# Cross-attention and quantised FFN on one core: first batch's weight preparation, k norm, inverse roots, probability buffers and weight loads rearranged

### Which function is being tuned?

```python
# x (4, 512, 512), ctx (4, 512, 512); q_w, k_w, ki_w, v_w, vi_w (512, 2048), o_w (2048, 512)
# 16 heads of 128; the first 257 rows of ctx are image keys, the other 255 are text keys
def attention(x, context, ...):
    q = rms_norm(x @ q_w + q_b, nq_s).reshape(B, S, H, D)          # norm over all 2048 columns
    k_txt = rms_norm(txt_ctx @ k_w + k_b, nkt_s).reshape(B, -1, H, D)
    k_img = rms_norm(img_ctx @ ki_w + ki_b, nki_s).reshape(B, -1, H, D)
    out = sdpa(q, k_txt, txt_ctx @ v_w + v_b) + sdpa(q, k_img, img_ctx @ vi_w + vi_b)
    return out.reshape(B, S, INNER) @ o_w + o_b
x = x + attention(layernorm(x), ctx, ...)
x = x + ffn(layernorm(x), w1, w2, w3)       # ternary weights, activations rounded to 8 bits
```

### What does the change do?

In the first head the square sum becomes the statistic of every chunk (the k and ki chunks had maxima by VectorE), statistics are reduced in eleven smaller groups, fourteen of the 24 high halves go from ScalarE to GpSimd, the chunks come in another order, and the constants of the last image key and of the bias (`bias_and_key_parts`) are made in the q part. The inverse roots of the layernorm of x and of the q and k norms are made by GpSimd with a power of -0.5. The k norm works on four columns per partition, is put on diagonals and spread by a product with ones, and its steps stand between the reads of the first three v tiles. Exponentials and probabilities have six buffers each (eight and four before). SyncE issues the weight loads of the core, half of them as half chunks; ScalarE issued them before. In the later heads the load of (WKI, 1) stands ahead of the large transpose, and the store after it stands behind the loads of (WK, 2) and (WKI, 2). From the second batch on ScalarE's head waits for the last product with v and no longer for the last low probabilities, and the bias is added to x tile by tile among the key tiles.

```diff
+        ring = sb("ring", [P, 12, 512], F32)
...
+        RING = 6
+        def exps(n):
+            return ring[:, n % RING, :]
+        def probs(n):
+            return ring[:, RING + n % RING, :].bitcast(F16)
...
+        POOL_HIGH = [(WKI, 0), (WKI, 1), (WV, 2), (WVI, 2), (WKI, 2), (WV, 3), (WVI, 3), (WKI, 3), (WO, 0), (WO, 1),
+                     (WV, 0), (WVI, 0), (WO, 2), (WO, 3)]
+        ACT_HIGH = [(WQ, 0), (WQ, 1), (WQ, 2), (WQ, 3), (WK, 0), (WK, 1), (WK, 2), (WK, 3), (WV, 1), (WVI, 1)]
...
# SyncE, head of the later batches
                 load(WK, 1)
+                sp.wait_ge(s_qk, 32 * b + 16)
+                load(WKI, 1)
                 sp.wait_ge(s_tern, 2 * b)
                 sp.dma_start_transpose(f_turned.rearrange("p (m r) -> p m r", r=P), f_tern).then_inc(s_ttr, 16)
-                sp.wait_ge(s_qk, 32 * b + 16)
-                load(WKI, 1)
-                sp.wait_ge(s_ttr, 16 * b)
-                sp.dma_start(ffn_t[w, :, :], f_turned).then_inc(s_tst, 16)
                 sp.wait_ge(s_qk, 32 * b + 20)
                 load(WK, 2)
                 load(WKI, 2)
+                sp.wait_ge(s_ttr, 16 * b)
+                sp.dma_start(ffn_t[w, :, :], f_turned).then_inc(s_tst, 16)
...
# SyncE, core
+            def weights(b, u):
+                if u == 0:
...
+                    sp.wait_ge(s_v, 16 * b + 4)
+                    load(WV, 2)
+                    load(WVI, 2)
...
+                for u0, w0, c0, w1, c1 in ((5, WV, 3, WVI, 3), (12, WO, 0, WO, 1), (28, WO, 2, WO, 3)):
+                    if u0 <= u < u0 + 2:
+                        load_half(w0, c0, u - u0)
+                    if u0 + 2 <= u < u0 + 4:
+                        load_half(w1, c1, u - u0 - 2)
...
+                    weights(b, u)
...
-                    sp.dma_start_transpose(pt[:, h % 2, :, i * P:(i + 1) * P], p16[:, n % 4, :])\
+                    sp.dma_start_transpose(pt[:, h % 2, :, i * P:(i + 1) * P], probs(n))\
...
# GpSimd
+            def split_high(w, c):
+                col = split_wait(pool, w, c)
+                pool.tensor_scalar(split_target(made(w, c) - 1, 0), source(w, c)[0], sw[:, col:col + 1], None,
+                                   ALU.mult).then_inc(s_wph, 1)
+            def layernorm_root(b):
+                pool.wait_ge(s_lvar, b + 1)
+                pool.tensor_tensor(lnr[:, 1, :], lnag[:, :, 1], minus_half[:, :], ALU.pow).then_inc(s_sql, 1)
+            def norm_root(r, count):
+                pool.wait_ge(s_ssr, count)
+                pool.tensor_tensor(r[:, 1, :], r[:, 0, :], minus_half[:, :], ALU.pow).then_inc(s_sqn, 1)
...
# ScalarE, core: the loads leave it
-                    weights(b, s)
...
# VectorE: the k norm
+            def k_norm_sum(b):
+                dve.wait_ge(s_ssq, 2 * b + 2)
+                dve.tensor_scalar(rk[:, 0, :], bank[4][:, 0:NT], 1.0 / INNER, EPS_RMS, ALU.mult, ALU.add)\
+                   .then_inc(s_ssr, 1)
             def k_norm(b):
-                dve.wait_ge(s_ssq, 2 * b + 2)
-                dve.tensor_scalar(rtmp[:, 0, :], bank[4], 1.0 / INNER, EPS_RMS, ALU.mult, ALU.add).then_inc(s_ssr, 1)
                 dve.wait_ge(s_sqn, 2 * b + 2)
-                step(dve.reciprocal(rkb, rtmp[:, 1, :]))
-                step(dve.tensor_tensor(rtmp[:, 2, :], rkb, rkb, ALU.mult))
...
+                newton(rk)
+                for t in range(NT):
+                    ins = dve.tensor_scalar(diag[:, t * P:(t + 1) * P], ident[:, :], rk[:, 3, t:t + 1], None, ALU.mult)
+                ins.then_inc(s_kdg, 1)
+            def k_norm_rows(b):
+                dve.wait_ge(s_kbc, b + 1)
                 for (c0, c1), col in zip(GROUPS, (14, 13)):
+                    ins = dve.tensor_scalar(rkb[:, c0:c1], bank[4][:, c0:c1], sc[:, col:col + 1], None, ALU.mult)
...
             def core(b):
-                for job in JOBS[1][:EARLY_JOBS]:
-                    job_read(b, job)
+                k_norm_sum(b)
+                job_read(b, JOBS[1][0])
+                k_norm(b)
+                job_read(b, JOBS[1][1])
+                k_norm_rows(b)
+                job_read(b, JOBS[1][2])
...
-                        wait(dve, s_plo, n - 7)
+                        wait(dve, s_plo, n - RING + 1)
...
# TensorE
-                pe.matmul(bank[4], ones[:, :], acc_k[:, :], start=True, stop=True).then_inc(s_ssq, 1)
+                for t in range(NT):
+                    mm = pe.matmul(bank[4][:, t:t + 1], acc_k[:, t * P:(t + 1) * P], ones[:, 0:1], start=True,
+                                   stop=True)
+                mm.then_inc(s_ssq, 1)
+            def k_norm_spread(b):
+                pe.wait_ge(s_kdg, b + 1)
+                for t in range(NT):
+                    mm = pe.matmul(bank[4][:, t * P:(t + 1) * P], ones[:, :], diag[:, t * P:(t + 1) * P], start=True,
+                                   stop=True)
+                mm.then_inc(s_kbc, 1)
```

More of the change, by code:

```diff
@@ L401, in split_target, with split_wait @@
             return halves(flat)
+        def split_wait(eng, w, c):
+            n = made(w, c) - 1
+            _, loaded, value = source(w, c)
+            eng.wait_ge(loaded, value)
+            eng.wait_ge(s_sw, GROUP_OF[w, c] + 1)
+            before = [e[2] for e in SPLITS[:n]].count(SPLITS[n][2])
+            if before:
+                eng.wait_ge(s_wst[SPLITS[n][2]], 16 * before)
+            if (w, c) in SPLIT_FREE:
+                eng.wait_ge(s_qk, SPLIT_FREE[w, c])
+            return STAT_COL[w, c]
         LOADS = [[(WQ, 0), (WK, 0), (WK, 2), (WV, 0), (WV, 2), (WO, 0)],
@@ L407, in build, with loaded_pieces @@
         PLACE = {e: (j, n) for j in range(4) for n, e in enumerate(LOADS[j])}
+        IN_HALVES = {(WQ, 0), (WQ, 1), (WV, 3), (WVI, 3), (WO, 0), (WO, 1), (WO, 2), (WO, 3)}
+        def loaded_pieces(b, j, n):
+            past = [LOADS[j][k % 6] for k in range(4, 6 * b + n + 1)]
+            return sum(2 if e in IN_HALVES else 1 for e in past)
         def weight_ready(eng, b, w, c):
@@ L502, in load_x_raw @@
                 else:
-                    for a in range(2):
-                        sp.dma_start(x_kt[:, a], x_view[b][:, 2 * a:2 * a + 2, :]).then_inc(s_xin, 16)
+                    sp.dma_start(x_kt[:, a], x_view[b][:, 2 * a:2 * a + 2, :]).then_inc(s_xin, 16)
             def load_context_raw(b):
@@ L578, in first_head @@
                 load_raw(WVI, 1)
[L579 to L583, removed]
+                for n in range(18, 22):
                     store_split(n)
+                sp.wait_ge(s_wlo, made(WVI, 0))
                 sp.dma_start(xres[:, :, :], x_view[0]).then_inc(s_xres, 16)
+                for n in range(22, 24):
+                    store_split(n)
                 for t in (4, 5):
@@ L651, in row @@
                     load_row(b, c)
+            def weights(b, u):
+                if u == 0:
+                    if b == 0:
+                        for t in (0, 1):
+                            sp.wait_ge(s_wst[t], 16 * [e[2] for e in SPLITS].count(t))
+                    sp.wait_ge(s_v, 16 * b + 4)
+                    load(WV, 2)
+                    load(WVI, 2)
+                if u == 5:
+                    if b == 0:
+                        for t in (2, 3):
+                            sp.wait_ge(s_wst[t], 16 * [e[2] for e in SPLITS].count(t))
+                    sp.wait_ge(s_v, 16 * b + 8)
+                if u == 12:
+                    sp.wait_ge(s_v, 16 * b + 12)
+                if u == 28:
+                    sp.wait_ge(s_v, 16 * b + 16)
+                for u0, w0, c0, w1, c1 in ((5, WV, 3, WVI, 3), (12, WO, 0, WO, 1), (28, WO, 2, WO, 3)):
[3 more added lines that the diff above has]
+                        load_half(w1, c1, u - u0 - 2)
+                if b < NB - 1:
+                    if u == 44:
+                        sp.wait_ge(s_op, 16 * b + 4)
+                    if u == 60:
+                        sp.wait_ge(s_op, 16 * b + 8)
+                    for u0, c in ((44, 0), (60, 1)):
+                        if u0 <= u < u0 + 2:
+                            load_half(WQ, c, u - u0)
             def core(b):
@@ L716, in context_max, with statistics @@
                 pool.partition_all_reduce(amx[:, 17:18], mx[:, 17:18], P, RMAX).then_inc(s_camx, 1)
[L718 to L719 removed]
+            def statistics(g):
+                c0, c1 = group_cols(g)
+                pool.wait_ge(s_ast, sum(len(es) for es in STAT_GROUPS[:g + 1]))
+                pool.partition_all_reduce(astat[:, c0:c1], stat[:, c0:c1], P, RADD).then_inc(s_arq, 1)
+            def split_high(w, c):
[8 more added lines that the diff above has]
+                pool.tensor_tensor(r[:, 1, :], r[:, 0, :], minus_half[:, :], ALU.pow).then_inc(s_sqn, 1)
             def qk_high(b, ph, j):
@@ L725, in qk_high, with add_bias @@
                 pool.tensor_copy((qt, kt)[ph][:, 0, j, :], bufa[:, j % 4, :]).then_inc(s_qkh, 1)
-            def add_bias(b):
+            def add_bias(b, t):
```

(173 more changed lines are left out.)

271 lines of the change are left out of this document (128 added, 143 removed).

### What did one profiled run look like?

How to read it: one execution, slowest core, us unless ns; L and a number is a source line. 1 busy time by engine, 2 the same in 40 slices (tenths; PEclk the granted TensorE clock), 3 DMA queues, 4 the chain that set the end, 5 groups by cost and what they waited for, 6 DMA issues and landing times.

```text
span 1510.0 us, 22397 instructions
## 1 busy us (share of the span) xinstructions
PE 1242.2 (82%) x6431; PEld 630.3 (42%) x6447; DVE 1120.5 (74%) x2965; ACT 923.5 (61%) x2080; POOL 494.1 (33%) x1002
## 2 busy tenths in 40 slices
PE   2867349889996997899969879899888888978887
PEld 1335214334444743343548323334574333434443
DVE  4887667889766587898664858895836787958885
ACT  4469836767365665674556646764754675737774
POOL 0221103445322143452221434541313344524442
PEclk9988779999998998999989989999989898999999
DMA  9256757788665548887645497877364878760000
GB/s 356 119 212 250 270 215 173 158 180 153 152 211 151 204 131 177 160 174 160 226 131 216 116 181 151 179 138 224 108 240 126 171 145 144 133 238 37 33 30 35
DMA packets 343424, 249.60 MB, mean 165 GB/s; under 512 B 290673, under 2 KB 307697, under 8 KB 328210
## 3 DMA queue, kind: packets, MB, share of 16 engines
q1 hardware_dynamic: 337576, 208.37, 53.5%
q10 hardware_dynamic: 5738, 39.92, 8.5%
HBM read 138.91 MB, written 36.86 MB: 116 GB/s over the span
## 4 chain that ended last, share of the span: by engine, by line
PE 25%; DVE 22%; issue 15%; DMA 13%; ACT 8%; POOL 3%; DVEq 0%; POOLq 0%; ACTq 0%; SPq 0%
DMA pt<-wide 13%; PE psum L1720 8%; PE psum L1722 7%; PE psum L1721 7%; DVE wide L1556 5%; ACT buf L1036 4%; DVE buf L1540 2%; POOL snmax L772 2%; DVE qt L1664 2%; DVE qt L1635 1%; PE psum L1936 1%; DVE qt L1662 1%; DVE rob L1401 1%; DVE xres L1510 1%; DVE smax L1540 1%
## 5 line engine op out<-in xcount | busy, mean ns | idle before, releaser
L1036 ACT ACTIVATE buf<-buf,snmax 128x257 f32<-128x257 f32 (+1 forms) x512 | 254.6, 499 | 95.5 <-POOL snmax L772 95.4
L1720 PE MATMUL psum<-xc,ws 128*128 128x255 f16 (+2 forms) x768 | 243.4, 317 | 81.1 <-issue 35.9
L1721 PE MATMUL psum<-xc,ws 128*128 128x255 f16 (+2 forms) x768 | 243.4, 317 | 0.0
L1722 PE MATMUL psum<-xc,ws 128*128 128x255 f16 (+2 forms) x768 | 243.2, 317 | 0.0
L1540 DVE CUSTOM_DVE_ANT_0 buf<-psum,rob,rq 128x257 f32<-128x257 f32 (+1 forms) x512 | 224.9, 476 | 1.5 <-PE psum L1722 1.5
L1556 DVE SCALAR_TENSOR_TENSOR wide<-buf,srp,wide 128x257 f16<-128x257 f32 (+1 forms) x512 | 223.3, 479 | 0.4 <-ACT wide L1046 0.3
L1046 ACT ACTIVATE wide<-buf,srp 128x257 f16<-128x257 f32 x256 | 128.1, 500 | 98.3 <-DMA pt<-wide 98.0
L782 POOL TENSOR_SCALAR wide<-buf,srec 128x255 f16<-128x255 f32 x256 | 138.8, 542 | 149.7 <-DMA pt<-wide 129.6
L772 POOL TENSOR_SCALAR snmax<-smax 128x2 f32<-128x2 f32 x256 | 82.8, 324 | 215.4 <-DVE smax L1540 211.7
L1720 PE MATMUL psum<-kt,qt 128*128 128x512 f16 x256 | 101.7, 397 | 54.1 <-DVE smax L1540 53.0
L1720 PEld LDWEIGHTS psum<-xc,ws 128*128 128x128 f16 x768 | 77.7, 101 | 123.9 <-issue 78.7
(11 more groups left out here) (266 smaller groups left out, 2717.4 us busy)
## 6 DMA issues: line engine op xcount, KB each, us to landing
ws<-w_split SPq DMA_DIRECT2D x42, 1024.0 KB, 6.6
ws<-w_split ACTq DMA_DIRECT2D x38, 1024.0 KB, 6.2
w_split<-ws SPq DMA_DIRECT2D x16, 1024.0 KB, 5.0
w_split<-pt SPq DMA_DIRECT2D x8, 1024.0 KB, 11.0
vt<-in_L_ffn_w_dram SPq DMA_DIRECT2D x8, 704.0 KB, 9.2
ffn_t<-vt SPq DMA_DIRECT2D x3, 1408.0 KB, 7.3
qt<-in_L_xattn_q_w_dram SPq DMA_DIRECT2D x8, 512.0 KB, 9.5
vt<-in_ctx_dram SPq DMA_DIRECT2D x4, 1024.0 KB, 6.0
```

Source lines behind the costliest of these rows:

```text
L1036: e = act.activation(buf[:, n % 8, c0:c1], buf[:, n % 8, c0:c1], ACT.Exp, bias=snmax[:, n % 8, k:k + 1], accum_out=ssum[:, n % 8, k:k + 1])
L1720: pe.matmul(dst, lh, rh, start=first, stop=False)
L1721: pe.matmul(dst, lh, rl, start=False, stop=False)
L1722: return pe.matmul(dst, ll, rh, start=False, stop=last)
```

### How long did it take before?

| | |
|---|---|
| time, median of 3 runs | 1524.51 us (1521.91 to 1525.73) |
| profiled execution, own time | 1511.81 us |
| its span | 1510.0 us |
| TensorE busy | 1242.2 us (82%) |
| VectorE busy | 1120.5 us (74%) |
| ScalarE busy | 923.5 us (61%) |
| GpSimd busy | 494.1 us (33%) |
| mean granted TensorE clock | 0.931 of full speed |

### What was expected?

A different resource was taken to end each place: TensorE's waits and VectorE's low halves, the k norm's chain, delayed transposes under TensorE's busy time. Gains of 25, 24, 16 and 40 us sum to 105: 1420, put at 1425, range 1375 to 1475.

### Did it help?

New time over old: 0.938, so faster.

The changed kernel takes 1429.68 us (median of 4 runs, 1428.48 to 1433.12) where the kernel before takes 1524.36 us (median of 4 runs, 1521.91 to 1525.73). The ratio is 0.938, with a 95% interval of 0.936 to 0.940: 94.7 us less. The profiled executions took 1429.62 and 1511.81 us, so the two traces show 82.2 us of it; the kernel before varied from 1505.5 to 1525.7 us over all runs here, which were made on several chips.

What follows compares the result with a forecast made beforehand.

Steps and rivals of the forecast that it cites:

- the first head: First batch's head: key constants computed early, WO ahead of WV, maxima and fourteen high halves moved; 25 us gained once.
- k norm: K norm on the chain, 524.0 to 532.8 us: four columns take 4 to 5 us, saving 16 us over four batches.
- the later heads: Each later head: TensorE waits about 12 us for key weights; an earlier load saves 8, three times: 24 us.
- the cores: Four batches' cores: six buffers and half loads shorten delays of probability transposes; 10 us per batch, 40 us in all.
- GpSimd is slower at them, but it mostly waits: First head: reason given for moving fourteen high halves from ScalarE to GpSimd, within the 25 us gain.
- the bound: Core: TensorE already busy 163 of 184 us, so at most 21 us per batch could be gained.
- so at most 21 us per batch is there: Core: upper limit on the gain, from TensorE busy 163 of 184 us; 10 us per batch was counted.
- The mechanism in the cores: Core: whole-chunk loads overtake transposes of the probabilities, 12.0 us on the chain in one such place.
- the wait for key weights: Later heads: second image chunk's load stands behind the ternary transpose; moving it ahead saves 8 of 12 us, three times.
- The way to the other side: GpSimd's high halves delay key casts, stretching the first head 40 us, and loads delay transposes: 1545 us; slower had chance 0.05.
- Its second half: Every core: loads, now in the transposes' own queue, hold the transposes back; part of the 1545 us case.

### Why was the prediction right in sum and wrong in two of its parts?

The forecast was 1425 us: gains of 105 us were added up, and about 100 of them taken, since some would overlap. The time is 1429.68 us, 94.7 us less than before. The main cause of the outcome is the cores, which are 93.9 us shorter in the trace; 86.2 us of that come from six probability buffers and from the weights being loaded by SyncE between the transposes, and with these two alone undone the kernel took 1512.91 us where the kernel before took 1512.61 on that chip. That the sum came out was luck: the first head is 72.5 us worse than forecast (43.5 us longer, not 29 shorter, its k norm included), the cores are 53.9 us better, and the two errors nearly cancelled. The two traces differ by 82.2 us only, since the profiled execution of the kernel before took 1511.81 us.

The first head, up to the first score maximum, was forecast 25 us shorter, besides 4 us for its k norm, and is 43.5 us longer (225.8 to 269.3 us). The step that failed is "GpSimd is slower at them, but it mostly waits": idle time on average said nothing of where in the order its work would fall. Each high half takes 5.4 us there and 2.0 on ScalarE, and it stands in a loop: the high half, then the low half, then the free buffer, then the load of the next raw chunk, its square sum, its scale and the next high half. With all high halves given back to ScalarE, and the key half first in its round, the first score maximum came at 185.5 us in place of 269.3, and the kernel took 1345.28 us, 0.888 of the time before in place of 0.938. So GpSimd's share of the work costs 83.8 us, and the rest of what was done to the first head gains 40.3, more than the 29 that were counted for the whole. Putting the key halves first while GpSimd still makes them gave back 4.3 us only, so the order within a round is a small part. That GpSimd needs 5.4 us for each of fourteen halves in the loop is the large one; the reductions of the statistics, which stand in GpSimd's queue between the halves, were not tried apart from it. The Trainium skill, page "GPSIMD Engine Reference", section "4.1 Engine selection", sends elementwise work to VectorE and calls one-input operations on GpSimd roughly line-rate. No run here made a high half on VectorE; the trace does not bear out the line-rate, since this one-input operation took 5.43 us on 2048 columns, 2.7 times ScalarE's time and 2.3 times the 2.34 us of VectorE's low half, which reads two tensors of that size.

The cores were forecast 40 us shorter and are 93.9 us shorter. The step that failed is the bound: TensorE busy for 163 of 184 us, "so at most 21 us per batch is there". The second core fell from 181.9 to 158.7 us and the fourth from 190.8 to 163.4. Busy time is not a floor while the granted clock is below full: it was 0.94 of the upper of its two levels (1.2 and 2.4 GHz) in the second core, in which TensorE was idle 20.7 us; with most of the idle time gone it is 1.00, and the same products take 154.2 us in place of 163.3. With the four buffers and the old loads put back, the waits came back and the clock fell to 0.92, with TensorE busy for 162.8 us. Under the bound, 10 us per core was a cautious share; the second core gave back 14.9 us of the idle time and 9.0 us of busy time.

The mechanism in the cores was named rightly: transposes of the probabilities were held up by large loads, 12.0, 9.3 and 11.8 us in three places of the second core's chain before, each right behind the issue of two whole chunks. Six buffers hide this and the new loads shorten it. With four buffers alone put back the kernel took 1448.43 us (0.957), with the loads alone put back 1461.63 us (0.966). Of the load change, issuing single chunks between the transposes in their own queue, in place of pairs from ScalarE's, carries most (57.9 us of the cores' sum, with four buffers) and the halves little (6.8 us). The number of chunks at a time is the likelier cause, and not the queue: with four buffers and the old loads, the slowest transposes took 5.9 to 9.1 us beside a single chunk from ScalarE's queue and 9.5 to 15.4 us beside a pair. No run altered the queue alone.

The later heads went as forecast. The wait for key weights fell from 11.7 to 4.4 us in the second batch (8 of 12 were counted). The 4.4 us are left because the next two loads still stand behind the ternary transpose: they are issued right after it, at 508.7 us, and the wait ends at 518.2. From the product of the k norm to the first score maximum the time fell from 11.4 us (524.04 to 535.45) to 7.3 us (546.20 to 553.48), where 4 per batch were counted. Three heads together: 36 us forecast, 32.4 measured.

The way to the other side that was named, GpSimd's high halves stretching the first head by 40 us, is what happened in size, by another route: key casts held up behind the halves were named, but in the trace VectorE waits 78.7 us for high halves and not for a key cast, and TensorE waits for low halves. Its second half, loads in the transposes' queue holding them back in every core, was the reverse of what happened.

What stays open: the 83.8 us are not divided between GpSimd's rate and what stands behind the halves in its queue, the 40.3 us that the other edits of the first head gained are not divided among them, and 7.7 us of the cores' gain belong to parts that were not tried alone.

### What carries over to other kernels?

Work given to an idle engine must be priced at its place in the loop it joins, not by that engine's share of idle time: fourteen operations at 5.4 us in place of 2.0 are 48 us more work and cost 83.8 us, in a loop in which loads, statistics and matmuls of the next round waited behind them. Where a steady stage is bound by short transfers that share the DMA engines with large loads, issue the loads one at a time between them and give the producer more buffers; expect the two to overlap (56 and 65 us alone, 86 together). And do not take TensorE's busy time as a floor while its granted clock in that stretch is below 1.00.

### What did the runs show of the hardware that was not expected?

A low half on VectorE, which reads two tensors, takes 2.34 us by itself and 5.82 us when it begins together with a high half on GpSimd. Three of the 24 low halves begin so and take 5.75 to 5.82 us; the others take 2.34 to 2.70. GpSimd's timeline in the changed kernel at one of the three:

```profile
218.17 5.45 POOL L810 TENSOR_SCALAR ws<-xres,sw 128x2048 f16<-128x2048 f32 x1 [7.96 <-issue]
223.62 5.43 POOL L810 TENSOR_SCALAR ws<-ring,sw 128x2048 f16<-128x2048 f32 x1
```

VectorE's in the same stretch: the first low half ends 0.4 us after GpSimd's second high half, and the next one has the time of an undisturbed one.

```profile
223.65 5.82 DVE L1320 SCALAR_TENSOR_TENSOR ws<-xres,sw,ws 128x2048 f16<-128x2048 f32 x1 [8.28 <-POOL ws L810]
229.39 2.34 DVE L1320 SCALAR_TENSOR_TENSOR ws<-ring,sw,ws 128x2048 f16<-128x2048 f32 x1
```

GpSimd's operation keeps its 5.43 us; VectorE alone pays. The Trainium skill, page "GPSIMD Engine Reference", section "8. Key points", says that GpSimd shares its SBUF interfaces with VectorE and that instructions with two SBUF inputs contend; the trace agrees, and here the VectorE operation lost 3.5 us.

A transpose is delayed by loads from another engine's queue as well: 13.12 us beside two whole chunks issued by ScalarE, with a median of 3.3 us from issue to landing over that core, up to 9.1 us beside a single chunk from there, and 6.2 to 8.0 us beside single chunks in its own queue. The Trainium skill, page "DMA: Bandwidth & Descriptors", section "Rules for kernel authors", says that DMAs from different issuing engines run on the same 16 DMA engines and interleave, so that spreading them brings no bandwidth; the trace agrees that another queue gave the transposes no protection.
